# A sparse graph attention layer on eight cores: eight neighbours besides the first in place of fifteen, bk by eight more columns of Wq, ff2 in halves, new step orders

## The diff under test

The list of found places per row is cut from fifteen after the first to eight: the second search of `rest_keys` is gone, and all lists and the tiles made from them are shorter (`REST` 7 in place of 14). A row with more ones than that raises the flag through a new count (`hits`). The term q times bk, which was a product on GpSimd and a reduction on VectorE for each tile, comes from eight more columns of Wq, made once on chip as sums of Wq times bk, with eight more entries of the bias row. `ff2` is two steps per tile, one for each half of the hidden columns. All four step lists are new; that of TensorE holds nine `keep` in place of fifteen.

```diff
-REST = SLOTS - 2
+REST = FOUND - 1
 NEAR = 2
+SCORED = 1 + NEAR + REST
 CORES = 8
...
+
 TENSOR_STEPS = steps("""
-    qk_over:0 tail_over:0 keep:0 keep:0 keep:0
-    keep:0 keep:0 keep:0 prefix:0 own_kv:0 list:0 own_q:0 turn:0.0 own_kv:1 own_q:1 own_kv:2 turn:0.1 keep:0 keep:0 keep:0 keep:0 prefix:1
-    own_q:2 own_kv:3 turn:1.0 spread_T:0 list:1 own_q:3 qx:0 near_k:0.0 turn:0.2 keep:0 rest_kv:0 spread_T:1 near_k:0.1
-    turn:1.1 near_v:0.0 turn:1.2 keep:0 near_v:0.1 back:0 near_k:1.0 mxe:0 rest_kv:1 qx:1 ctx:0 prefix:2 near_v:1.0
-    near_v:1.1 near_k:1.1 turn:2.0 list:2 keep:0 keep:0 ctxT:0 turn:3.0 near_k:2.0 turn:2.1 back:1 wo:0 near_k:2.1 turn:2.2 mxe:1
-    keep:0 spread_T:2 rest_kv:2 prefix:3 qx:2 near_v:2.0 list:3 turn:3.1 near_v:2.1 qx:3 ctx:1 h1T:0 spread_T:3 near_k:3.0
-    ff1:0.0 back:2 ctxT:1 near_k:3.1 turn:3.2 mxe:2 wo:1 ff1:0.1 rest_kv:3 ctx:2 ff2:0 ctxT:2 h1T:1 near_v:3.0 back:3
-    wo:2 mxe:3 ff1:1.0 ff1:1.1 near_v:3.1 h1T:2 ctx:3 ff2:1 ctxT:3 ff1:2.0 wo:3 ff1:2.1 h1T:3 flags:0 ff2:2 ff1:3.0
-    ff1:3.1 ff2:3
+    qk_over:0 keep:0 keep:0 tail_over:0 keep:0 keep:0 prefix:0 keep:0 list:0 own_kv:0 turn:0.0 own_q:0 own_kv:1
+    own_q:1 own_kv:2 own_q:2 own_kv:3 turn:0.1 prefix:1 own_q:3 list:1 turn:1.0 spread_T:0 near_k:0.0 qx:0 turn:0.2
+    near_k:0.1 rest_kv:0 keep:0 near_v:0.0 spread_T:1 turn:1.1 near_k:1.0 near_v:0.1 back:0 keep:0 near_k:1.1 keep:0
+    mxe:0 turn:1.2 prefix:2 rest_kv:1 qx:1 list:2 ctx:0 near_v:1.0 turn:2.0 near_v:1.1 near_k:2.0 ctxT:0 keep:0
+    turn:3.0 back:1 turn:2.1 wo:0 turn:2.2 spread_T:2 mxe:1 near_k:2.1 rest_kv:2 prefix:3 qx:2 near_v:2.0 near_v:2.1
+    turn:3.1 qx:3 ctx:1 h1T:0 list:3 near_k:3.0 spread_T:3 ff1:0.0 back:2 near_k:3.1 ctxT:1 mxe:2 ff2:0.0 turn:3.2
+    wo:1 ff1:0.1 ctx:2 rest_kv:3 ff2:0.1 ctxT:2 near_v:3.0 back:3 h1T:1 near_v:3.1 wo:2 ff1:1.0 mxe:3 ff1:1.1 ff2:1.0
+    h1T:2 ctx:3 ff2:1.1 ctxT:3 ff1:2.0 wo:3 ff1:2.1 ff2:2.0 h1T:3 ff2:2.1 flags:0 ff1:3.0 ff1:3.1 ff2:3.0 ff2:3.1
 """)
 SCALAR_STEPS = steps("""
-    qk:0 tail:0 own:0 turn:0.0 square:0.0 own:1 turn:0.1 own:2 turn:1.0 own:3 spread_T:0 qx:0 turn:0.2 rest_kv:0
-    spread_T:1 turn:1.1 turn:1.2 square:3.0 exp_near:0 exp_rest:0 square:3.1 rest_kv:1 qx:1 turn:2.0 ctxT:0 turn:3.0
-    turn:2.1 square:1.0 turn:2.2 spread_T:2 exp_near:1 exp_rest:1 rest_kv:2 qx:2 root1:0 turn:3.1 qx:3 h1T:0
-    spread_T:3 ff1:0.0 ctxT:1 exp_near:2 square:2.0 exp_rest:2 turn:3.2 ff1:0.1 root1:1 rest_kv:3 square:1.1 ctxT:2
-    h1T:1 root2:0 root1:2 exp_rest:3 exp_near:3 ff1:1.0 ff1:1.1 h1T:2 square:2.1 square:0.1 ctxT:3 ff1:2.0 root1:3
-    ff1:2.1 h1T:3 root2:1 ff1:3.0 ff1:3.1 root2:2 root2:3
+    qk:0 tail:0 square:0.1 turn:0.0 own:0 own:1 square:1.0 own:2 turn:0.1 own:3 turn:1.0 spread_T:0 qx:0 turn:0.2
+    rest_kv:0 square:2.1 spread_T:1 turn:1.1 square:2.0 exp_near:0 turn:1.2 exp_rest:0 rest_kv:1 qx:1 turn:2.0 ctxT:0
+    turn:3.0 turn:2.1 exp_near:1 turn:2.2 spread_T:2 square:1.1 exp_rest:1 rest_kv:2 qx:2 root1:0 turn:3.1 qx:3 h1T:0
+    square:3.0 spread_T:3 ff1:0.0 exp_near:2 ctxT:1 exp_rest:2 square:3.1 turn:3.2 root1:1 ff1:0.1 rest_kv:3
+    square:0.0 ctxT:2 h1T:1 ff1:1.0 exp_near:3 exp_rest:3 root1:2 ff1:1.1 root2:0 h1T:2 ctxT:3 ff1:2.0 root2:1 root1:3
+    ff1:2.1 h1T:3 ff1:3.0 ff1:3.1 root2:2 root2:3
 """)
 VECTOR_STEPS = steps("""
-    find:0.0 find:0.1 near_key:0 rest_keys:0 pairs:0 find:1.0 index:0 find:1.1 near_key:1 rest_keys:1 find:2.0 pairs:1
-    bk_score:0 find:2.1 near_key:2 index:1 rest_keys:2 find:3.0 near_prod:0 rest_score:0 place:0 near_score:0 max:0
-    less:0 bk_score:1 less_rest:0 weigh_near:0 weigh_rest:0 find:3.1 ctxn:0 pairs:2 near_prod:1 index:2 rest_score:1
-    place:1 near_score:1 max:1 less:1 near_key:3 bk_score:2 rest_keys:3 less_rest:1 weigh_near:1 pairs:3 norm1:0
-    bk_score:3 weigh_rest:1 nh:0 near_prod:2 index:3 rest_score:2 place:2 ctxn:1 near_score:2 max:2 less:2 less_rest:2
-    near_prod:3 weigh_near:2 norm1:1 weigh_rest:2 near_score:3 nh:1 rest_score:3 place:3 ctxn:2 norm2:0 max:3 norm1:2
-    less:3 less_rest:3 nh:2 weigh_rest:3 weigh_near:3 ctxn:3 norm2:1 flags:0 norm1:3 nh:3 flags2:0 norm2:2 norm2:3
-    norm2b:3
+    find:0.0 find:0.1 near_key:0 rest_keys:0 pairs:0 bq_bk:0 index:0 wq_bk:0 find:1.0 find:1.1 near_key:1 rest_keys:1
+    find:2.0 pairs:1 find:2.1 index:1 near_key:2 near_prod:0 rest_keys:2 near_score:0 rest_score:0 place:0 find:3.0
+    max:0 less:0 near_prod:1 less_rest:0 weigh_near:0 pairs:2 weigh_rest:0 find:3.1 index:2 ctxn:0 rest_score:1
+    place:1 near_score:1 max:1 less:1 near_key:3 less_rest:1 rest_keys:3 weigh_near:1 norm1:0 pairs:3 weigh_rest:1
+    nh:0 near_prod:2 near_score:2 rest_score:2 index:3 place:2 ctxn:1 max:2 less:2 less_rest:2 weigh_near:2
+    weigh_rest:2 norm1:1 hits:0 nh:1 near_prod:3 ctxn:2 rest_score:3 place:3 near_score:3 max:3 norm2:0 flags:0 less:3
+    norm1:2 less_rest:3 weigh_near:3 nh:2 weigh_rest:3 ctxn:3 norm2:1 norm1:3 nh:3 norm2:2 flags2:0 norm2:3 norm2b:3
 """)
 GPSIMD_STEPS = steps("""
-    near:0.0 near:0.1 near:1.0 q_add:0 rest:0 own:0 near:1.1 q_add:1 q_bk:0 q_bk:1 near:2.1 rest:1 bias_x:0
-    rest_prod:0 near:3.0 near:2.0 weigh_own:0 add_rows:0 rest_prod:1 q_add:2 q_add:3 q_bk:2 own:1 rest:2 near:3.1
-    q_bk:3 bias_x:1 weigh_own:1 own:2 add_rows:1 rest_prod:2 rest:3 own:3 bias_b2:0 weigh_own:2 bias_x:2 add_rows:2
-    bias_x:3 rest_prod:3 residual:0 weigh_own:3 residual:1 add_rows:3 residual:2 residual:3 affine:0 affine:1 affine:2
+    near:0.0 bq_bk:0 near:0.1 wq_bk:0 rest:0 near:1.0 q_add:0 q_add:1 near:1.1 q_add:2 own:0 rest:1 bias_x:0 near:2.1
+    rest_prod:0 bias_x:1 near:2.0 bias_x:2 near:3.0 own:1 q_add:3 weigh_own:0 add_rows:0 own:2 rest_prod:1 rest:2
+    weigh_own:1 near:3.1 bias_b2:0 rest_prod:2 residual:0 add_rows:1 rest:3 own:3 weigh_own:2 add_rows:2 residual:1
+    rest_prod:3 bias_x:3 weigh_own:3 add_rows:3 affine:0 affine:1 residual:2 residual:3 affine:2
...
     HU = KF // U
     QW = D + H
-    KV = D
+    KV = H + D
 
     ctx = ExitStack()
...
+        wqkv = sb("wqkv", [P, KD, H + 3 * D])
         wo = sb("wo", [P, KD, D])
...
+            def bias_product(_):
+                pool.wait_ge(qk_ready, 1)
+                nc.gpsimd.tensor_tensor(bq_bk[:, :], qk_b[:, H:QW], qk_b[:, QW:QW + D], ALU.mult).then_inc(col_prod, 1)
+
+            def weight_product(_):
+                pool.wait_ge(qk_ready, 1)
+                pool.wait_ge(wqkv_in, 16)
+                nc.gpsimd.tensor_tensor(wq_bk[:, :, :], wqkv[:, :, H:QW], qk_b[:, QW:QW + D].unsqueeze(1).to_broadcast([P, KD, D]), ALU.mult).then_inc(col_prod, 1)
+
             def q_add(t):
 
                 pool.wait_ge(own_read, t + 1)
-                pool.wait_ge(qk_ready, 1)
-                nc.gpsimd.tensor_tensor(QB[:, t, 0:D], QB[:, t, 0:D], qk_b[:, 0:D], ALU.add).then_inc(q_added, 1)
-
-            def q_times_bk(t):
-
-                pool.wait_ge(q_added, t + 1)
-                if t > 0:
-                    pool.wait_ge(q_ready, t)
-                nc.gpsimd.tensor_tensor(qbk[:, :], QB[:, t, 0:D], qk_b[:, D:2 * D], ALU.mult).then_inc(qbk_ready, 1)
+                pool.wait_ge(col_ready, 1)
+                nc.gpsimd.tensor_tensor(QB[:, t, :], QB[:, t, :], qk_b[:, 0:QW], ALU.add).then_inc(q_added, 1)
...
             def own_out(t):
                 act.wait_ge(own_done, t + 1)
-                nc.scalar.copy(QB[:, t, 0:D], own_q_p[t % 2])
+                nc.scalar.copy(QB[:, t, :], own_q_p)
...
-            def bk_score(t):
-
-                dve.wait_ge(qbk_ready, t + 1)
-                nc.vector.tensor_reduce(QB[:, t, D:QW], heads(qbk[:, :]), AX, ALU.add).then_inc(q_ready, 1)
+            def bias_column(_):
+                dve.wait_ge(col_prod, 1)
+                nc.vector.tensor_reduce(qk_b[:, 0:H], heads(bq_bk[:, :]), AX, ALU.add).then_inc(col_ready, 1)
+
+            def weight_column(_):
+                dve.wait_ge(col_prod, 2)
+                nc.vector.tensor_reduce(wqkv[:, :, 0:H], wq_bk[:, :, :].rearrange("p k (h d) -> p k h d", h=H), AX, ALU.add).then_inc(col_ready, 1)
...
             def rest_keys(t):
 
-                apart(dve)
-                st.mark(nc.vector.match_replace(rest_k[:, :], best[:, t, 0:FOUND], found_p[:, 1:SLOTS], 0.0))
-                st.wait()
-                apart(dve)
...
-                st.mark(nc.vector.max(best[:, t, FOUND:SLOTS], rest_k[:, :]))
-                st.wait()
                 st.mark(nc.vector.tensor_scalar(valid_p, best[:, t, 1:1 + REST], 0.0, None, ALU.is_gt))
...
-                st.mark(nc.vector.tensor_scalar(lim[:, t, 2:SLOTS + 1], best[:, t, 0:SLOTS - 1], LIFT, MASKED, ALU.mult, ALU.add))
+                st.mark(nc.vector.tensor_scalar(lim[:, t, 2:SCORED], best[:, t, :], LIFT, MASKED, ALU.mult, ALU.add))
...
             def near_score(t):
                 dve.wait_ge(near_k_read, t + 1)
-                dve.wait_ge(q_ready, t + 1)
                 dve.wait_ge(own_prod, t + 1)
...
+            def count_hits(_):
+
```

(131 more changed lines are left out.)

2 lines of the change are left out of this document (removed).

## What the kernel has to compute

```python
mask = adj + eye(n)                          # adj: 4096 x 4096 int32, a one with probability 0.000488
q = (h @ Wq.T + bq).reshape(n, 8, 32)        # k with Wk, bk and v with Wv, bv likewise
scores = einsum('nhd,mhd->hnm', q, k) / sqrt(32)
scores = where(mask == 0, -1e9, scores)
attn = softmax(scores, axis=-1)
ctx = einsum('hnm,mhd->nhd', attn, v).reshape(n, 256)
h1 = layer_norm(h + ctx @ Wo.T + bo, ln1_g, ln1_b)
ff = relu(h1 @ W1.T + b1) @ W2.T + b2        # 256 to 1024 to 256
h2 = layer_norm(h1 + ff, ln2_g, ln2_b)
```

## The kernel as it stood

| | before |
|---|---|
| median of 3 runs | 116.03 us (115.83 to 116.19) |
| the profiled execution | 116.72 us, its slowest core's span 115.0 us |
| PE busy | 94.2 us (82%) |
| DVE busy | 70.0 us (61%) |
| ACT busy | 52.6 us (46%) |
| POOL busy | 47.4 us (41%) |
| chain that ended last | PE 44%, DMA 26%, DVE 16%, issue 5% |
| fillers (`keep`, L935) | 30 matmul instructions, 9.7 us |

### Profiler output for the unedited kernel

How to read it: one execution, slowest core, us unless ns; L and a number is a source line. 1 busy time by engine, 2 the same in 40 slices (tenths; PEclk the granted TensorE clock), 3 DMA queues, 4 the chain that set the end, 5 groups by cost and what they waited for, 6 DMA issues and landing times.

```text
span 115.0 us, 1630 instructions; the slowest of 8 cores (110.6 to 115.0 us)
## 1 busy us (share of the span) xinstructions
PE 94.2 (82%) x442; PEld 69.7 (61%) x442; DVE 70.0 (61%) x217; ACT 52.6 (46%) x135; POOL 47.4 (41%) x69
## 2 busy tenths in 40 slices
PE   0709999997979645999959999999999998999600
PEld 0104276655646325868835767968898896899400
DVE  2007584976998079498988999886672454140240
ACT  3212210581342214490563544976777976617310
POOL 4000403093722905269609917757036802920500
PEclk9999999999999997699999999999999999999996
DMA  2999999999999940894021001000000000020020
GB/s 43 291 208 280 310 322 339 338 352 292 239 249 273 275 162 9 296 348 177 0 46 51 6 3 46 0 0 0 0 6 0 0 0 0 0 95 2 6 94 9
DMA packets 3712, 14.85 MB, mean 129 GB/s; under 512 B 626, under 2 KB 1650, under 8 KB 2420
## 3 DMA queue, kind: packets, MB, share of 16 engines
q1 hardware_dynamic: 2976, 13.11, 35.7%
q0 software_dynamic: 576, 1.57, 6.6%
q10 hardware_dynamic: 148, 0.02, 0.2%
HBM read 14.17 MB, written 0.52 MB: 128 GB/s over the span
## 4 chain that ended last, share of the span: by engine, by line
PE 44%; DMA 26%; DVE 16%; issue 5%; SPq 3%; ACT 2%; POOL 0%; DVEq 0%; POOLq 0%
DMA adjb<-in_adj 17%; PE ps L1089 12%; PE ps L1076 11%; DMA work<-in_x,idx 9%; DVE raw L656 6%; PE ps L1022 5%; PE ps L1015 5%; PE ps L1005 3%; PE ps L1059 3%; PE ps L1046 2%; SPq L307 1%; PE ps L935 1%; DVE st L793 1%; PE ps L994 1%; SPq L313 1%
## 5 line engine op out<-in xcount | busy, mean ns | idle before, releaser
L656 DVE FIND_INDEX8 raw<-ones,adjb 128x8 uint32<-128x2056 int32 x8 | 18.3, 2294 | 0.0
L1076 PE MATMUL ps<-h1T,w 128*128 128x128 f32 x128 | 15.4, 276 | 0.0
L502 ACT ACTIVATE work<-adjb 128x2048 uint8<-128x2048 int32 x8 | 15.3, 1917 | 0.1
L1076 PEld LDWEIGHTS ps<-h1T,w 128*128 128x128 f32 x128 | 15.0, 192 | 0.3 <-ACT h1T L565 0.2
L388 POOL DMA_INDIRECT work<-in_x,raw x4 | 4.2, 1050 | 18.6 <-DVE raw L656 13.4
L530 ACT COPY work<-ps 128x256 f32<-128x256 f32 x12 | 4.5, 376 | 12.7 <-PE ps L994 12.7
L935 PE MATMUL ps<-qk_b,ident 128*128 128x256 f32 x30 | 9.7, 467 | 0.0
L1005 PE MATMUL ps<-wqkv,work 128*128 128x256 f32 x32 | 8.8, 400 | 0.7 <-ACT Vs L514 0.7
L994 PE MATMUL ps<-ident,work 128*128 128x128 f32 x24 | 4.8, 282 | 5.3 <-DMA work<-in_x,idx 3.4
L388 POOL DMA_INDIRECT work<-in_x,near_idx x4 | 4.1, 1016 | 12.2 <-DVE near_idx L676 8.8
L1015 PE MATMUL ps<-wqkv,work 128*128 128x256 f32 x32 | 9.0, 414 | 0.0
(11 more groups left out here) (138 smaller groups left out, 194.7 us busy)
## 6 DMA issues: line engine op xcount, KB each, us to landing
adjb<-in_adj SPq DMA_DIRECT2D x8, 1024.0 KB, 19.3
w<-in_w1T SPq DMA_DIRECT2D x1, 1024.0 KB, 6.4
w<-in_w2T SPq DMA_DIRECT2D x1, 1024.0 KB, 9.9
wqkv<-in_wqkvT SPq DMA_DIRECT2D x1, 768.0 KB, 13.1
xTs<-in_xT SPq DMA_DIRECT2D x1, 512.0 KB, 14.2
xr<-in_x_own SPq DMA_DIRECT2D x1, 512.0 KB, 27.9
out_rows<-ob SPq DMA_DIRECT2D x4, 128.0 KB, 2.3
wo<-in_woT SPq DMA_DIRECT2D x1, 256.0 KB
```

The source lines that it names most:

```text
L502: nc.scalar.activation(junk, adjb[:, i * UW:i * UW + HALF], ACT.Square, accum_out=sq[:, i:i + 1]).then_inc(squared, 1)
L656: nc.vector.max_index(raw[:, t, b * FOUND:(b + 1) * FOUND], ones8[:, :], adjb[:, i * UW:(i + 1) * UW]).then_inc(found, 1)
L1076: ins = nc.tensor.matmul(dst[:, j * P:(j + 1) * P], w1[:, k, c * P:(c + 1) * P], h1T[:, k, :], start=(k == 0), stop=(k == KD - 1))
```

## Timing with the edit

The kernel now needs 4.0% less time.

The kernel takes 111.75 us, the median of four runs (111.19 to 120.82), against 116.11 us before: 4.4 us less by the medians, and a ratio of 0.960 with an interval of 0.953 to 0.967.

A forecast was written before the change was run, and what follows sets the result against it. The prediction took TensorE's queue from about 44 us on to set the end. Gains of 3 (groups), 1 (index), 0.5 (ff2 half) and 1 (fillers), less 1 (new waits), gave 4.5 us: 111.6 us, range 109.6 to 114.6.

The forecast's parts named there:

- TensorE sets the end from about 44 us on: TensorE's queue: nearly full from about 44 us up to the tail, so it sets when the kernel ends.
- The second tile's rest gather leaves about 3 us earlier: VectorE makes the second tile's index before the third tile's keys, so its gather, issued at 37.85 us, leaves 3 us earlier.
- The doubt put beside it: TensorE's transpose of that gather stays near 44 us, behind mxe:0, which waits for tile 0's maximum from VectorE.
- Three groups of near keys and values in the gap, 3 us: Three groups, 1.03 us each, move ahead of turn:1.2 into TensorE's idle gap, taking 3 us off the queue behind.
- The third tile's index earlier, 1 us: The index no longer waits for near_prod:1, taking about 1 us of TensorE's idle time from 54 to 60 us.
- Half of ff2 ahead of h1T:3, 0.5 us: On TensorE, half of ff2:2 moves ahead of h1T:3 and fills the 0.5 us wait there.
- Fewer fillers, 1 us: Three fewer fillers behind turn:1.2 on TensorE, 1.02 us per pair of matmuls; counted as 1 us because some fill waits.
- New waits, 1 us against: Some 1 us returns as new waits, because VectorE has more work ahead of find:3.0.
- The way to the slower side: A later find:3.0 delays back:0 and mxe:0 ahead of turn:1.2; 4.5 us and 0.8 more lost, 116.8 us; slower chance 0.08.

## Afterwards

### Why the prediction was right, and where its steps were not

The total was right: 111.6 us was forecast and 111.75 us measured. Its idea was right too, that TensorE's queue sets the end and that work moved into its gap pays. Several sizes missed, in both directions, and a loss by the clock, which the change removed, was not in it.

The main cause of the outcome is the new step orders together with ff2 in halves, which stand in TensorE's queue ahead of steps that would wait. The code of the kernel before, with its fifteen neighbours and its bk product and reduction for each tile, run in the new orders with ff2 in halves, took 0.963 of the time before; the changed kernel takes 0.960. The new code in the old orders took 1.0005. What the shorter lists and the eight columns add in the new orders is the 0.3% between the first two, less than the measurement resolves; in the profiled executions TensorE's queue from 44 us on is 1.2 us shorter with them, so up to about 1 us of the 4.4 may be theirs.

In what follows turn:1.2 is TensorE's transpose of the second tile's rest gather, ahead of which the kernel before waited. back:0 and mxe:0 are small matmuls for the first tile, whose operands VectorE makes; prefix:2 is one for the third tile's list. h1T:2, h1T:3 and ctx:3 belong to the last two tiles and also wait for VectorE, and turn:3.2 transposes the last rest gather.

- **TensorE sets the end from about 44 us on.** Right. In the changed kernel it is busy 25.00 of 25 us from 70 to 95 us, and from turn:1.2 it needs 56.7 us to the end of the last ff2 matmul (46.28 to 102.9) where it needed 64.0 (44.28 to 108.3). Of these 7.3 us, 2.0 are given back because turn:1.2 starts later on the slowest core. On average of the eight cores the stretch is 5.9 us shorter (57.1 in place of 63.0) and starts 0.9 us later, against 5.5 and 1 us in the forecast.
- **The second tile's rest gather leaves about 3 us earlier.** Missed. On the slowest core it left at 38.77 us, before at 37.85: its index stands behind find:2.1, and VectorE, though it had less to do, waited 1.5 us there for the adjacency load. On average of the eight cores it left 1.7 us earlier. The doubt put beside it was right: turn:1.2 stayed behind mxe:0, which waited 0.6 us for the maximum, and it started at 42.3 to 46.3 us, before at 41.6 to 44.3.
- **Three groups of near keys and values in the gap, 3 us.** Right in kind and size: with the three groups put back behind turn:1.2 the kernel took 2.4 us more by the ratios and 3.1 by the medians. A row's 1.03 us overlaps the next group; from start to start a group takes 0.87 us (52.03 to 52.90 us), so three are 2.6. That run also showed a clock of 0.51 from 44 to 50 us on its slowest core. The kernel before had lost about 1.7 us in this way on its slowest core, with a clock of 0.72 behind a wait of 2.0 us; in the changed kernel all eight cores show 1.00. This was not in the forecast.
- **The third tile's index earlier, 1 us.** Missed outside the core from which it was read. The gather left at 53.22 us in place of 56.35, and the wait of 1.4 us for it is gone on the slowest core. But the other seven cores had waited 0.4 us or less for it, and after the change seven of the eight wait 0.5 to 1.9 us: the gather leaves as early or earlier on all, and on most TensorE comes to it earlier by more. This step was not undone by itself, so its own size stays open.
- **Half of ff2 ahead of h1T:3, 0.5 us.** This is the step that was mis-sized most: with ff2 whole again the kernel took 3.3 us more. Only the wait of 0.5 us in the old trace had been priced. In the new orders with ff2 whole there are 1.4 us ahead of h1T:2 and h1T:3, 1.0 ahead of turn:3.2 for its gather and 0.4 at ctx:3, right behind h1T:2; in the changed kernel a half stands ahead of each of the first three, and all of these waits are gone. The tighter order makes the waits, and the halves fill them.
- **Fewer fillers, 1 us.** Not settled: three fillers put back cost 0.2 us by the ratios and 0.9 by the medians, both inside the noise, and 1.0 us of TensorE's queue on average of the cores. The 1.02 us read for one filler was measured while the clock was low; at full clock it is 0.5 to 0.6 us, so three are 1.6 us, and part of it lies in time in which TensorE waits.
- **New waits, 1 us against.** Right on average, too small on the slowest core. There back:0, mxe:0 and prefix:2 wait 2.6 us in all for VectorE; the first two stand ahead of turn:1.2 and show as its later start, 2.0 us on the slowest core and 0.9 on average.
- **The way to the slower side** was a later find:3.0 that holds up back:0 and mxe:0. It did come later, at 43.33 us in place of 40.91 on the slowest core, and turn:1.2 with it by 2.0 us, but the groups ahead of it used the time.

How the 7.3 us on the slowest core are made up can be estimated from the rows: 2.6 us for the three groups, 1.6 for three fillers, 1.7 for the clock, and 1.1 for waits behind turn:1.2 (2.1 before, 1.0 after). That is 7.0 of 7.3. The sum of the forecast, 4.5 us, met the measured 4.4 us in part by luck on this core: 1.7 us of clock and 0.6 more for the fillers, which had not been counted, made up for a start that was 1 us later than allowed for and for groups and waits that gave 0.4 us less each. What an undoing run measures is not a share of the total: the groups' 2.4 us and the halves' 3.3 us together are already more than the whole gain, since either undone alone spoils the clock or the waits of the rest.

The smaller work is not worthless by nature. With ff2 whole, the new code took 0.988 and the old code 1.011 in the same orders, 2.3% apart with intervals that do not touch: the last tile's gather left 1.6 us earlier, its wait was 1.0 in place of 2.0 us, and the clock behind it, 0.93 over 25 us on the slowest core with the old code (about 1.8 us), was 1.00. With the halves in front of that wait, the same shortening is mostly hidden.

By the Trainium skill, Perfetto Trace Analysis, section "Optimization Strategies", one should speed up the engines that TensorE waits for. Here that holds with ff2 whole (1.011 to 0.988); with other work ahead of the waits it brought no time that the intervals show (0.963 to 0.960).

### What to carry to other kernels

Where one engine with a fixed queue sets the end, look first for work that is ready and can stand ahead of each step that waits; a long step cut in two gives two such pieces. Price the cut by the waits of the new order and not of the old one, where they do not yet exist. Shortening the producer and filling the wait buy mostly the same microseconds, so they don't add up: here the smaller work was worth 2.3% without the filling and 0.3% with it. A reorder alone can lose (1.011 here) if it leaves nothing to fill the waits that it makes. And read a wait on all cores before pricing it: the 1.4 us for the third tile's gather stood on one core of eight.

### What was not expected of the hardware

The granted clock made a gap dearer than its length. The slowest core of the kernel before waited 2.0 us and showed 0.72 over the next window of six microseconds, an estimated loss of 1.7 us; with the three groups put back behind turn:1.2 the slowest core waited 2.7 and 1.4 us and showed 0.51, 2.9 us. Of the other cores of the kernel before, core 0 waited nearly as long at the same step (1.9 us) and core 1 longer (3.4 us), and both showed 1.00, so the length of the wait alone does not tell. Durations read behind such a wait, as the 1.02 us of a filler, are not those at full clock.

The halves of the adjacency rows for the third tile were there later after than before: on core 3 find:2.0 ran at 28.72 us without a wait before, and at 30.53 us after a wait of 2.46 us in the changed kernel, though the loads are issued in the same order. The first rest gather goes out 5 us earlier now (19.4 in place of 24.9 us) and shares the transfer engines with them; that this is the reason was not tested.
